# First stage of a graph network: all 25 chunks written out, eight buffers for four, loads and stores in pairs

## The chip, the cores and the metric

The kernel runs on one core of a Trainium2 chip. A core has TensorE (PE), VectorE (DVE), ScalarE (ACT), GpSimd (POOL) and SyncE (SP); here SP does no arithmetic, it only issues transfers between the chip's memory (HBM) and the core. The metric is the device time of one execution in microseconds (us), as a median over runs.

## What is computed (reference, cut)

Two layers of a graph network on 6250 nodes with 256 features. The whole first layer begins with this, and only this part is touched by the change:

```python
xn = _layernorm(x, axis=-1)                 # x: (6250, 256)
h = (x @ W).reshape(N, H, C)                # here x is xn, W is (256, 256), H = 4 heads
a_src = jnp.einsum('nhc,hc->nh', h, att_src)
a_dst = jnp.einsum('nhc,hc->nh', h, att_dst)
...                                         # edge softmax over 106250 edges, segment_sum
x = x + _L0_gnn_ref(xn, ...) + _L0_mix_ref(xn[None], ...)[0]
x = x + _L0_ffn_ref(_layernorm(x, axis=-1)[None], ...)[0]
...                                         # second layer, the same kinds of stages
```

## The kernel before, in words

The program is a row of stages with a barrier between them. The first, `front0`, is the one in question. It cuts the nodes into 25 chunks of 250 rows (`CHUNKS`, `CH`), and a chunk lies as 125 partitions of two rows. For each chunk `u`:

- SP loads its rows into a slot of `xt` (`load`; `rows_dma` makes two transfers of it, 112 partitions and 13).
- DVE takes mean and variance (`ln_stats`, L150 to L155), POOL raises the variance to the power -0.5 (L285), DVE makes the bias of the normalization (`finish`, L343).
- ACT normalizes into `xn` (`normalize`, L396). PE transposes (`transposes`, L436), ACT copies the transposed chunk to a slot of `xnT` (`turn`, L404), PE multiplies by the weights (`products`, L446), and ACT copies the product to a slot of `hrow` and its last eight columns to `adst_all` (`rows`, L412 and L413).
- SP stores `xnT` to HBM and `hrow` to the table `tab0` (`store`: three transfers).

Every fourth chunk from the eighth on (u = 7, 11, 15, 19, 23) DVE also cuts the logits of eight tiles into three bf16 parts (`split`, L353 to L356), in the one buffer `parts`, and SP writes these to `dst_tab` (`store_dst`). A split waits until an earlier `store_dst` has landed (semaphore `s_tb`), as it overwrites that buffer.

`xt`, `xnT` and `hrow` have four slots each. `chunks_unrolled` writes chunks 0 to 11 out, runs 12 to 23 in a loop of three turns of four chunks, with addresses from registers, and writes chunk 24 out. All five engines have this loop. The order on SP is written by hand, and its queue is in order: in the step of chunk `u` it waits for the slot, issues the load of `u`, in every fourth step a `store_dst`, and then the store of chunk `u - 5`. The engines meet by semaphores: `s_xn` counts normalized chunks, `s_hrow` copied half chunks, `s_dp` finished parts. The statistics of chunk `u` wait for the normalization of chunk `u - 2` (`s_xn`), as the scales have two slots. Three pieces of DVE work come once: `fold` (u = 1), `floats` (u = 5), `relative` (u = 8).

Of the kernel before, what the change touches and what calls it, by code (L numbers as in the profile page):

```python
# [25 lines left out]
C = 256  # L26
# [141 lines left out]
def front0(env, acc, den, iota, adst_all):  # L168
# [7 lines left out]
    with ExitStack() as ctx:  # L176
# [6 lines left out]
        xt = sb("xt", [R, 4, 2, C])  # L183
# [3 lines left out]
        xnT = sb("xnT", [128, 4, 2, CH])  # L187
        hrow = sb("hrow", [R, 4, 2, TAB0])
# [14 lines left out]
        s_x = [sem(f"f0_x{i}") for i in range(4)]  # L203
# [5 lines left out]
        with nc.Block() as block:  # L209
            @block.sync  # L210
            def _(sp):
                def load(u, s):
                    rows_dma(sp, xt[:, s, :, :], x_v[u], s_x[s])
# [82 lines left out]
            def _(v):  # L296
# [64 lines left out]
                def step(u, s, lo, hi):  # L361
                    v.wait_ge(s_x[s], (u // 4 + 1) * 32)
                    if lo >= 2:
                        v.wait_ge(s_xn, u - 1)
# [2712 lines left out]
```

## Time and profile before

| what | us |
|---|---|
| median of 3 runs (3237.02 to 3240.03) | 3238.55 |
| the profiled execution, its own time | 3240.04 |
| its span in the trace | 3238.3 |
| first stage in the trace (first load issued to first transfer of the next stage) | 2.28 to 111.99 |
| chunks 12 to 23, start of statistics of 12 to that of 24 | 54.40 to 96.25 |

The span is the time from the first to the last instruction; 1.7 us of the execution lie outside it. The stages follow one another, so that time saved in the first stage comes off the end, as long as the others stay as they are. A line of the trace names the line of the kernel, the engine, the operation and its tiles; "SPq" is the time that SP needs to issue a transfer, not that of the transfer; what stands in brackets is the idle time of the engine ahead of it and what ended it. In the table by stretches the columns are the stretch, its length, the busy time (and count) of PE, PEld (weight loads), DVE, ACT and POOL, the granted PE clock (1.00 is 2.4 GHz), the mean busy share of the 16 transfer engines, and GB/s.

### The profile page before, as it was taken

The numbers are of one execution on the slowest core, as the hardware profiler recorded it, in microseconds if no ns is written. First come the engines' busy times: TensorE is split into PE (matmuls) and PEld (weight loads), VectorE is DVE, ScalarE is ACT, GpSimd is POOL, SyncE is SP. The second block draws the span as 40 slices with busy tenths as digits, with TensorE's granted clock in tenths as the row PEclk, the third lists the DMA queues.
The fourth block names the chain that finished last, engine by engine and source line by source line (L and its number), as shares of the span: only waits on it lengthen the run. The fifth ranks groups of instructions, "written<-read, shape, count | busy, mean of one in ns | idle before, by whom it ended". The sixth has DMA issues, their size and how long they took to land. (4 is left out here: it accounts for less than half of the span.)

```text
span 3238.3 us, 77721 instructions
## 1 busy us (share of the span) xinstructions
PE 2751.8 (85%) x21804; PEld 2114.4 (65%) x21804; DVE 2280.9 (70%) x6670; ACT 1449.5 (45%) x4676; POOL 1823.1 (56%) x1962
## 2 busy tenths in 40 slices
PE   6678788777778788699997999999999999888498
PEld 4466666666666666588886565555555556577387
DVE  5577777777777777666665777777777777768422
ACT  5333333333333236533332566666666666158122
POOL 3577777777777731011112777777777777611254
PEclk9788888988988889899997999999999999999699
DMA  6544444444444557633232444444444444346121
GB/s 186 171 114 111 113 113 116 113 113 113 113 111 113 134 128 199 173 89 87 80 91 86 116 119 117 116 117 117 117 117 119 117 113 125 96 121 191 53 56 46
DMA packets 247977, 375.72 MB, mean 116 GB/s; under 512 B 90414, under 2 KB 154502, under 8 KB 247658
## 3 DMA queue, kind: packets, MB, share of 16 engines
q0 software_dynamic: 89712, 230.26, 25.9%
q1 hardware_dynamic: 156378, 140.84, 15.7%
q10 hardware_dynamic: 1696, 2.62, 0.2%
q14 instruction: 139, 1.14, 0.1%
q8 instruction: 52, 0.85, 0.1%
HBM read 310.75 MB, written 62.84 MB: 115 GB/s over the span
## 5 line engine op out<-in xcount | busy, mean ns | idle before, releaser
L593 POOL DMA_INDIRECT e_rows<-tab,e_ix x750 | 708.9, 945 | 231.3 <-issue 227.6
L2019 POOL DMA_INDIRECT e_rows<-tab,e_ix x660 | 624.0, 945 | 203.9 <-issue 189.4
L1019 PE MATMUL e_pU<-e_ohp,e_rows 128*128 128x128 f32 x3340 | 509.4, 319 | 5.3 <-DVE e_ohp L867 5.2
L1019 PEld LDWEIGHTS e_pU<-e_ohp,e_rows 128*128 128x128 f32 x3340 | 474.0, 228 | 23.5 <-issue 6.2
L2188 DVE TENSOR_TENSOR e_msg<-e_pW,e_rows 128x384 f32<-128x384 f32 x834 | 422.4, 548 | 0.0
L2251 PE MATMUL e_pU<-e_msg,e_oh 128*32 128x128 f32 (+1 forms) x6672 | 371.3, 310 | 20.5 <-DVE sum L2144 20.5
L2251 PEld LDWEIGHTS e_pU<-e_msg,e_oh 128*32 128x32 f32 x6672 | 245.8, 112 | 168.4 <-issue 122.2
L2237 PE MATMUL e_pW<-e_w,e_hT 64*128 64x256 f32 x1668 | 315.4, 429 | 46.3 <-DVE e_msg L2188 40.0
L702 ACT COPY e_ohT<-e_pT 64x640 bf16<-64x640 bf16 x167 | 114.6, 686 | 522.5 <-PE e_pT L1000 497.5
L2186 DVE TENSOR_TENSOR e_msg<-e_pW,e_rows 128x256 f32<-128x256 f32 x417 | 175.3, 420 | 178.6 <-PE e_pW L2237 152.5
L1000 PE MATMUL e_pT<-e_identB,e_oh 128*64 128x128 bf16 x835 | 85.6, 241 | 232.0 <-DVE e_oh L494 203.5
L867 DVE TENSOR_TENSOR e_ohp<-window,e_p 128x1280 f32<-128x1280 f32 x167 | 245.7, 1471 | 0.1
L1718 POOL TENSOR_TENSOR m_rn<-m_ve,m_mhalf 125x2 f32<-125x2 f32 x50 | 45.6, 911 | 330.2 <-DVE m_ve L155 330.2
L2237 PEld LDWEIGHTS e_pW<-e_w,e_hT 64*128 64x128 f32 x1668 | 144.5, 189 | 131.4 <-DVE e_msg L2188 61.3
L1000 PEld LDWEIGHTS e_pT<-e_identB,e_oh 128*64 128x64 bf16 x835 | 58.6, 120 | 240.3 <-issue 238.7
L2072 ACT COPY e_us<-e_pU 96x512 f32<-96x512 f32 x139 | 80.9, 582 | 285.6 <-PE e_pU L2251 258.0
L2019 POOL DMA_INDIRECT e_rows<-tab,src x174 | 164.6, 946 | 70.9 <-issue 62.6
L2274 PE MATMUL e_pKV<-e_wkv,ffn_norm 128*125 128x512 f32 x400 | 191.5, 601 | 0.0
L817 DVE TENSOR_TENSOR sum<-sum,e_pU 64x128 f32 x334 | 95.5, 286 | 117.9 <-issue 103.8
L1891 PE MATMUL m_pH<-m_xnT,m_w 128*128 128x250 f32 x800 | 175.4, 377 | 3.5 <-DMA m_w<-in_L_ffn_W 3.5
L1904 PE MATMUL m_pO<-m_w,m_hT 128*125 128x256 f32 x800 | 176.7, 379 | 0.0
L2083 ACT ACTIVATE e_pKV<-e_pKV 125x64 f32<-125x64 f32 x800 | 165.5, 237 | 3.2
(457 smaller groups left out, 5596.7 us busy)
## 6 DMA issues: line engine op xcount, KB each, us to landing
e_rows<-tab,e_ix POOLq DMA_INDIRECT x1410
xnT<-f_xnT SPq DMA_DIRECT2D x25, 250.0 KB, 3.1
e_xk<-xnT SPq DMA_DIRECT2D x25, 250.0 KB
xnT<-b_xT SPq DMA_DIRECT2D x25, 250.0 KB, 3.0
m_xnT<-xnT SPq DMA_DIRECT2D x25, 250.0 KB
xnT<-m_xT SPq DMA_DIRECT2D x25, 250.0 KB, 2.9
ffn_norm<-xnT SPq DMA_DIRECT2D x25, 250.0 KB
tab<-f_hrow SPq DMA_DIRECT2D x25, 227.5 KB
```

The costliest lines, as they stand in the source:

```text
L593: nc.gpsimd.indirect_dma_start(out=rows[:, s, j, :], out_offset=None, in_=env["tab0"], in_offset=bass.IndirectOffsetOnAxis(ap=at[:, j:j + ...
L867: nc.vector.tensor_tensor(out=ohp[:, s % 3, :, :, :], in0=eq.unsqueeze(2).broadcast_to([P, GT, H0, W]), in1=p[:, s % 3, :, :].unsqueeze(3) ...
L1019: nc.tensor.matmul(pU[:, s % 2, 2 * W * k:2 * W * (k + 1)], rows[:, s, j, 128 * k:128 * k + 128], ohp[:, s % 3, j, 2 * k:2 * k + 2, :], st ...
L1891: last = nc.tensor.matmul(pH[:, f // 2, (f % 2) * CH:(f % 2 + 1) * CH], w1[:, j, k, 128 * c:128 * c + 128], xnT[:, s, k, :], start=k == 0, ...
L1904: last = nc.tensor.matmul(pO[:, t * C:(t + 1) * C], hT[:, s % 2, f, t * R:t * R + R], w2[:, f, :], start=f == 0, stop=f == NF - 1)
L2019: nc.gpsimd.indirect_dma_start(out=rows[:, r % PER, j, :], out_offset=None, in_=env["tab1"], in_offset=bass.IndirectOffsetOnAxis(ap=at[:, ...
L2083: last = nc.scalar.activation(head, head, ACT.Square, accum_out=(ssk, ssv)[b][:, t, h:h + 1])
L2186: nc.vector.tensor_tensor(out=m[:, :, 0:8:7, :], in0=wa[:, :, :, 0, :], in1=x0, op=ALU.mult)
L2188: last = nc.vector.tensor_tensor(out=m[:, j, 1:7, :].rearrange("p (b q) c -> p b q c", b=2), in0=wa[:, j, :, 1:2, :].broadcast_to([P, 2, 3 ...
L2237: last = nc.tensor.matmul(region(i)[:, n, :], hT[64 * n:64 * n + 64, r % 2, i, :], w2[64 * n:64 * n + 64, :], start=True, stop=True)
L2251: last = nc.tensor.matmul(u8[:, 0:8:2, :] if c == 0 else u8[:, 1:2 + 2 * c:2 * c, :], oh[:, r % 2, ST * i + j, c, :], m[:, 0:4, :] if c == ...
L2274: last = nc.tensor.matmul(pKV[0:R, :], xk[:, k, t * R:t * R + R], wkv[:, k, HID * b:HID * b + HID], start=k == 0, stop=k == 1)
```

## The change

`chunks_in_line` replaces `chunks_unrolled`: all 25 chunks are written out on all five engines, and no addresses come from registers. `xt`, `xnT` and `hrow` have eight slots (`RING0`). A load brings two chunks (0, 1 and 24 still come alone), so there are 14 loads in place of 25, with five semaphores in turn. A store takes two chunks: four transfers (`xnT` is stored in two halves `k`) where two chunks took six. The first five loads (eight chunks) are issued at once, ahead of the transfers of `destinations`. After that SP issues load `n` and then the store of chunks `2n - 10` and `2n - 9`; after chunk 24's load the rest of the stores follow. The compute steps are the same instructions in the same order.

```diff
-def chunks_unrolled(eng, body):
-    for u in range(12):
-        body(u, u % 4, u, u)
-    with eng.Fori(3, (CHUNKS - 1) // 4) as k:
-        for r in range(4):
-            body(k * 4 + r, r, 12, CHUNKS - 2)
-    body(CHUNKS - 1, (CHUNKS - 1) % 4, CHUNKS - 1, CHUNKS - 1)
+RING0 = 8
+
+def chunks_in_line(body):
+    for u in range(CHUNKS):
+        body(u, u % RING0)
...
-        xt = sb("xt", [R, 4, 2, C])
+        xt = sb("xt", [R, RING0, 2, C])
...
+        loads = [(0,), (1,)] + [(u, u + 1) for u in range(2, CHUNKS - 1, 2)] + [(CHUNKS - 1,)]
+        load_of = {u: n for n, us in enumerate(loads) for u in us}
+        s_x = [sem(f"f0_x{i}") for i in range(5)]
...
-                def load(u, s):
-                    rows_dma(sp, xt[:, s, :, :], x_v[u], s_x[s])
+                def load(n):
+                    u, m = loads[n][0], len(loads[n])
+                    if u >= RING0:
+                        sp.wait_ge(s_xn, u + m - RING0)
+                    rows_dma(sp, xt[:, u % RING0:u % RING0 + m, :, :].rearrange("p u t c -> p u (t c)"),
+                             x_v[u:u + m].rearrange("u p t c -> p u (t c)"), s_x[n % 5])
...
-                def store(u, s):
-                    sp.wait_ge(s_xnT, u + 1)
-                    sp.dma_start(env["xnT_d"][0][:, :, bass.ds(u * CH, CH)], xnT[:, s, :, :]).then_inc(s_sx[s], 16)
-                    sp.wait_ge(s_hrow, 2 * u + 2)
-                    rows_dma(sp, tab_v[u], hrow[:, s, :, :], s_st[s])
+                def store(u, m):
+                    i = u // 2 % 4
+                    sp.wait_ge(s_xnT, u + m)
+                    for k in range(2):
+                        sp.dma_start(env["xnT_d"][0][:, k, u * CH:(u + m) * CH].rearrange("p (u n) -> p u n", u=m),
+                                     xnT[:, u % RING0:u % RING0 + m, k, :]).then_inc(s_sx[i], 16)
+                    sp.wait_ge(s_hrow, 2 * (u + m))
+                    rows_dma(sp, tab_v[u:u + m].rearrange("u p t c -> p u (t c)"),
+                             hrow[:, u % RING0:u % RING0 + m, :, :].rearrange("p u t c -> p u (t c)"), s_st[i])
...
-                def step(u, s, lo, hi):
-                    if lo >= 4:
-                        sp.wait_ge(s_xn, u - 3)
-                    load(u, s)
-                    if lo >= 10 and s == 1:
-                        store_dst(u - 5, u - 9, 4)
-                    elif lo == 9:
-                        store_dst(4, 0, 4)
-                    if lo == 3:
-                        destinations()
-                    if lo == 5:
-                        sp.wait_ge(s_c, 1)
-                        turned("src", srcI, s_src)
-                    if lo >= 5:
-                        store(u - 5, (s - 5) % 4)
-                chunks_unrolled(sp, step)
+                for n in range(5):
+                    load(n)
+                destinations()
+                sp.wait_ge(s_c, 1)
+                turned("src", srcI, s_src)
+                for n in range(5, len(loads)):
+                    load(n)
+                    if n >= 8 and n % 2 == 0:
+                        store_dst(2 * n - 12, 2 * n - 16, 4)
+                    store(2 * n - 10, 2)
                 sp.wait_ge(s_zp, 1)
                 sp.dma_start(env["dst_tab"][N:NPAD, :], zpad[:, :]).then_inc(s_zp, 16)
+                store(CHUNKS - 7, 2)
+                store_dst(16, 12, 4)
+                store(CHUNKS - 5, 2)
                 store_dst(20, 16, 4)
-                for u in range(CHUNKS - 5, CHUNKS):
-                    store(u, u % 4)
+                store(CHUNKS - 3, 2)
+                store(CHUNKS - 1, 1)
                 store_dst(24, 20, 5)
...
-                    if lo >= 7 and s == 3:
+                    if u >= 7 and u % 4 == 3:
                         v.wait_ge(s_hrow, 2 * u - 6)
-                        split(2 * u - 14, 8, 8 * u - 56 if lo >= 11 else None)
+                        split(2 * u - 14, 8, 8 * u - 56 if u >= 11 else None)
```

How the order moves on SP, in the middle of the stage. In the rows below, "ISA" is an instruction that sets a register or waits, `f_xt` are the loaded rows, `xnT` and `tab` the two stores, `dst_tab` the parts; `f0_xn`, `f0_xnT`, `f0_hrow` and `f0_dst_parts` are the semaphores `s_xn`, `s_xnT`, `s_hrow` and `s_dp`. Before, one turn of the loop has four such steps; this is the one with a `store_dst`:

```order
L95 ISA [waits f0_xn]
L95 DMA f_xt<-in_x 112x512
L96 ISA
L96 DMA f_xt<-in_x 13x512
L95 ISA [waits f0_dst_parts]
L95 DMA dst_tab<-f_parts 112x4x24
L96 ISA
L96 DMA dst_tab<-f_parts 13x4x24
L229 ISA [waits f0_xnT]
L229 DMA xnT<-f_xnT 256x1x250
```

Now, in the same part of the stage, one load, one `store_dst` and one store stand for two chunks:

```order
L94 DMA f_xt<-in_x 112x2x512 [waits f0_xn]
L95 DMA f_xt<-in_x 13x2x512
L94 DMA dst_tab<-f_parts 112x4x24 [waits f0_dst_parts]
L95 DMA dst_tab<-f_parts 13x4x24
L236 DMA xnT<-f_xnT 128x2x250 [waits f0_xnT]
L236 DMA xnT<-f_xnT 128x2x250
L94 DMA tab<-f_hrow 112x2x520 [waits f0_hrow]
L95 DMA tab<-f_hrow 13x2x520
```

Behind a `store_dst` and its load there is now the store of a pair, whose second half waits for a later chunk's rows.

The second place is SP at the end of the stage, where the `store_dst` of the parts that DVE cut at u = 19 stands. Before, it is in the loop, right behind the load of chunk 21 (the rows shown above). Now it comes after the last load (chunk 24), two pair stores and the padding:

```order
L94 DMA f_xt<-in_x 112x512 [waits f0_xn]
L95 DMA f_xt<-in_x 13x512
L236 DMA xnT<-f_xnT 128x2x250 [waits f0_xnT]
L236 DMA xnT<-f_xnT 128x2x250
L94 DMA tab<-f_hrow 112x2x520 [waits f0_hrow]
L95 DMA tab<-f_hrow 13x2x520
L258 DMA dst_tab<-f_zpad 64x12 [waits f0_pad]
L236 DMA xnT<-f_xnT 128x2x250 [waits f0_xnT]
L236 DMA xnT<-f_xnT 128x2x250
L94 DMA tab<-f_hrow 112x2x520 [waits f0_hrow]
L95 DMA tab<-f_hrow 13x2x520
L94 DMA dst_tab<-f_parts 112x4x24 [waits f0_dst_parts]
```

The row `tab` ahead of this `store_dst` waits for the rows of chunk 19.

The third place is DVE at u = 23, now:

```order
L349 SCALAR_TENSOR_TENSOR f_rn<-f_mv,f_rn 125x2 [waits f0_rstd]
L352 COPY stats<-f_rn 125x4
L359 CAST f_parts<-dst_logits 125x8x4 [waits f0_store_dst,f0_hrow]
L362 TENSOR_TENSOR f_rest<-dst_logits,f_parts 125x32
L359 CAST f_parts<-f_rest 125x8x4
L362 TENSOR_TENSOR f_rest<-f_rest,f_parts 125x32
L359 CAST f_parts<-f_rest 125x8x4
L149 BN_STATS f_bn<-f_xt 125x6 [waits f0_xn,f0_x3]
```

Before, the same instructions stand there with the two waits on register instructions (L350, L353) ahead of the first of them; `f0_store_dst` is `s_tb`, and the last row is chunk 24's statistics.

## Rows read from the trace of the kernel before

**Rows 1.** The page: busy time of each engine, share of the span, instructions.

```profile
PE 2751.8 (85%) x21804; PEld 2114.4 (65%) x21804; DVE 2280.9 (70%) x6670; ACT 1449.5 (45%) x4676; POOL 1823.1 (56%) x1962
```

**Rows 2.** Table by stretches: whole stage, chunks 12 to 23, one loop turn.

```profile
54.40:96.25 41.85, 32.23 (x142) 22.35 (x141) 19.61 (x99) 26.81 (x84) 8.29 (x12) 0.96 0.77 220
64.54:78.50 13.96, 10.50 (x48) 7.15 (x48) 6.24 (x33) 8.54 (x27) 2.76 (x4) 1.00 0.77 218
2.28:111.00 108.72, 71.96 (x308) 53.27 (x308) 55.67 (x233) 58.31 (x176) 35.98 (x63) 0.94 0.68 196
```

**Rows 3.** Waits, 54 to 96: who for whom, us in total, times, longest.

```profile
DVE f_bn L150 <- DMA f_xt<-in_x: 16.2, 11, 2.8
```

**Rows 4.** Timeline (start, length), DVE and ACT, chunks 10 and 11, written out.

```profile
46.34 0.75 DVE L150 BATCH_NORM_STATS2 f_bn<-f_xt 125x6 f32<-125x256 f32 x2 [0.99 <-ACT f_xn L396]
...
47.82 1.09 ACT L396 ACTIVATE f_xn<-f_xt,f_rn 125x256 f32<-125x256 f32 x2 [0.43 <-DVE f_rn L343]
...
49.01 0.75 DVE L150 BATCH_NORM_STATS2 f_bn<-f_xt 125x6 f32<-125x256 f32 x2 [1.03 <-ACT f_xn L396]
```

**Rows 5.** Timeline, SP, in the loop: first and last of 22 issues.

```profile
64.54 0.35 SPq L95 DMA_DIRECT2D f_xt<-in_x  x1
...
78.50 0.35 SPq L95 DMA_DIRECT2D f_xt<-in_x  x1
```

**Rows 6.** Timeline, SP, written-out part: issues close behind one another.

```profile
26.07 0.33 SPq L95 DMA_DIRECT2D tab<-f_hrow  x1
...
28.37 0.61 SPq L95 DMA_DIRECT2D tab<-f_hrow  x1
...
29.48 0.78 SPq L95 DMA_DIRECT2D f_xt<-in_x  x1
```

**Rows 7.** Transfers: issues, count, KB, median us to landing.

```profile
xnT<-f_xnT SPq DMA_DIRECT2D x12, 250.0 KB, 3.1
dst_tab<-f_zpad SPq DMA_DIRECT2D x1, 1.5 KB, 2.6
```

**Rows 8.** Timeline, DVE, entry into the loop, and chunk 8.

```profile
37.67 0.75 DVE L150 BATCH_NORM_STATS2 f_bn<-f_xt 125x6 f32<-125x256 f32 x2 [0.23 <-issue]
...
53.70 0.18 DVE L353 CAST f_parts<-f_rest 125x32 bf16<-125x32 f32 x1 [0.43 <-issue]
54.40 0.75 DVE L150 BATCH_NORM_STATS2 f_bn<-f_xt 125x6 f32<-125x256 f32 x2 [0.52 <-issue]
```

**Rows 9.** Timeline, DVE, chunk 15 with its split.

```profile
64.08 0.75 DVE L150 BATCH_NORM_STATS2 f_bn<-f_xt 125x6 f32<-125x256 f32 x2 [1.40 <-DMA f_xt<-in_x]
...
66.02 0.18 DVE L353 CAST f_parts<-dst_logits 125x32 bf16 x1 [0.19 <-issue]
...
67.06 0.18 DVE L353 CAST f_parts<-f_rest 125x32 bf16<-125x32 f32 x1
```

**Rows 10.** Timeline, ACT, chunk 21's step: normalization to last copy.

```profile
90.90 1.09 ACT L396 ACTIVATE f_xn<-f_xt,f_rn 125x256 f32<-125x256 f32 x2 [2.13 <-DVE f_rn L343]
...
92.94 0.19 ACT L413 COPY dst_logits<-f_pH 125x8 f32 x1
```

**Rows 11.** Timeline, PE: after idle times, and at the stage's end.

```profile
46.29 0.65 PE L436 MATMUL f_pT<-ident,f_xn 125*128 125x125 f32 x4 [2.48 <-ACT f_xn L396]
47.18 3.32 PE L446 MATMUL f_pH<-f_wga,f_xnT 128*125 128x264 f32 x8 [0.25 <-ACT dst_logits L413]
51.13 1.95 PE L446 MATMUL f_pH<-f_wga,f_xnT 128*125 128x264 f32 x8
...
77.93 0.65 PE L436 MATMUL f_pT<-ident,f_xn 125*128 125x125 f32 x4 [1.71 <-ACT f_xn L396]
78.73 2.04 PE L446 MATMUL f_pH<-f_wga,f_xnT 128*125 128x264 f32 x8 [0.15 <-ACT dst_logits L413]
...
99.67 2.05 PE L446 MATMUL f_pH<-f_wga,f_xnT 128*125 128x264 f32 x8 [0.15 <-ACT dst_logits L413]
101.98 3.75 PE L446 MATMUL f_pH<-f_wga,f_xnT 128*125 128x264 f32 x16
```

More of the change, by code:

```diff
@@ L186, in front0 @@
                                  sb("rn", [R, 2, 2, 2]), sb("mhalf", [R, 2]))
-        xnT = sb("xnT", [128, 4, 2, CH])
-        hrow = sb("hrow", [R, 4, 2, TAB0])
+        xnT = sb("xnT", [128, RING0, 2, CH])
+        hrow = sb("hrow", [R, RING0, 2, TAB0])
         st = sb("st", [QB, NB, GE], I32)
@@ L281, in _, with step @@
                     pool.drain()
-                def step(u, s, lo, hi):
+                def step(u, s):
                     hold(pool, s_var, u + 1)
@@ L291, in step @@
                         nc.gpsimd.memset(den[:, n * ZC:end], 0.0)
-                chunks_unrolled(pool, step)
+                chunks_in_line(step)
                 pool.drain()
@@ L381, in step @@
                         split(2 * CHUNKS - 10, 10, 32 * 5)
-                chunks_unrolled(v, step)
+                chunks_in_line(step)
             @block.scalar
@@ L398, in normalize, with turn @@
                     last.then_inc(s_xn, 1)
-                def turn(u, s, lo):
-                    if lo >= 4:
-                        hold(act, s_sx[s], (u // 4) * 16)
+                def turn(u, s):
+                    if u >= RING0:
+                        hold(act, s_sx[s // 2], (u // RING0) * 32)
                     hold(act, s_T, u + 1)
@@ L405, in turn, with rows @@
                       .then_inc(s_xnT, 1)
-                def rows(u, s, lo):
-                    if lo >= 4:
-                        hold(act, s_st[s], (u // 4) * 32)
+                def rows(u, s):
+                    if u >= RING0:
+                        hold(act, s_st[s // 2], (u // RING0) * 32)
                     for t in range(2):
@@ L412, in rows, with step, transposes @@
                         nc.scalar.copy(hrow[:, s, t, :], pH[0:R, t, 0:TAB0])
[L413 to L424 removed]
+                        nc.scalar.copy(adst_all[:, 2 * u + t:2 * u + t + 1, :], pH[0:R, t:t + 1, C:C + 8]).then_inc(s_hrow, 1)
+                def step(u, s):
+                    normalize(u, s)
+                    if u >= 1:
+                        turn(u - 1, (s - 1) % RING0)
+                    if u >= 2:
+                        rows(u - 2, (s - 2) % RING0)
+                    if u == CHUNKS - 1:
+                        turn(u, s)
+                        rows(u - 1, (s - 1) % RING0)
+                        rows(u, s)
                         act.drain()
[L426 removed]
+                chunks_in_line(step)
             @block.tensor
             def _(pe):
[L430 removed]
+                def transposes(u, s):
                     pe.wait_ge(s_xn, u + 1)
[L432 removed]
+                    if u >= 2:
                         pe.wait_ge(s_xnT, u - 1)
@@ L438, in transposes, with products @@
                     last.then_inc(s_T, 1)
-                def products(u, s, lo):
+                def products(u, s):
                     pe.wait_ge(s_xnT, u + 1)
                     for t in range(2):
-                        if lo >= 1:
+                        if u >= 1:
                             pe.wait_ge(s_hrow, 2 * u + t - 1)
                         for k in range(2):
-                            last = nc.tensor.matmul(pH[0:R, t, 0:C + 8], xnT[:, s % 4, k, t * R:t * R + R], wga[:, k, :],
+                            last = nc.tensor.matmul(pH[0:R, t, 0:C + 8], xnT[:, s, k, t * R:t * R + R], wga[:, k, :],
                                                     start=k == 0, stop=k == 1)
@@ L457, in ranges, with step @@
                     last.then_inc(s_row, 1)
-                def step(u, s, lo, hi):
-                    if lo == 7:
+                def step(u, s):
+                    if u == 7:
                         ranges()
-                    transposes(u, s % 2, lo)
-                    if lo == 1:
+                    transposes(u, s % 2)
+                    if u == 1:
                         pe.wait_ge(s_wga, 1)
-                    if lo >= 1:
-                        products(u - 1, (s - 1) % 4, lo - 1)
-                    if lo == CHUNKS - 1:
-                        products(u, s, lo)
-                chunks_unrolled(pe, step)
+                    if u >= 1:
+                        products(u - 1, (s - 1) % RING0)
+                    if u == CHUNKS - 1:
+                        products(u, s)
+                chunks_in_line(step)
 def window_loop(env, iotaW, one_pass, dma_sems, groups, sems, width, bases):
```

43 lines of the change are left out of this document (14 added, 29 removed).

## The prediction

> **What bounds the kernel now.** I read the page first, then the table by stretches, then the waits and timelines of the first stage. By the page [rows 1] PE is busiest over the whole execution, but that mean comes from later stages, which the change leaves alone. The change can only be worth what the first stage loses, so all that follows is about 109 us of 3238 [rows 2].
>
> In that stage, chunks 12 to 23 take 41.85 us [rows 2], 3.49 us each, and no engine is full: DVE works 19.6 us of it, ACT 26.8, PE 32.2, the transfer engines 0.77 of it. The waits name the lack: DVE stands 16.2 us, in 11 pieces, waiting for loaded rows [rows 3].
>
> How fast would a chunk go with its rows there? In the written-out part chunks 10 and 11 have their rows, and their statistics start at 46.34 and 49.01 [rows 4]: 2.67 us apart. That is a ring of dependences: statistics and scale until ACT starts (47.82 less 46.34, 1.48 us), normalization 1.09 us, a hand-over of 0.1 us, and only then the statistics of the chunk after next, since the scales have two slots. More slots for rows don't shorten this ring, so 2.67 us is the floor.
>
> Why are the rows late? SP's loop turn runs from 64.54 to 78.50 [rows 5] with 22 issues (eight for loads, twelve for stores, two for parts) in 13.96 us, 0.63 us an issue slot. The issue shown takes 0.35 us of its slot; between issues lies register work. The waits show none for SP in this stretch: SP issues without pause, and its 13.96 us for four chunks are the 3.49 us. Loads stand in line behind stores there.
>
> **The change part by part.**
>
> *Fewer issues.* Four chunks need 12 issues for loads and stores (14 with parts) in place of 20 (22). In the written-out part an issue takes 0.33 us when the queue is free [rows 6]; two issued close behind others took 0.61 and 0.78. Even at 0.78 fourteen issues are 10.9 us, against 4 x 2.67 = 10.7 for the ring; at the mean of the three rows, 0.57, they are 8.0. So SP stops being the limit. How long a pair's issue takes the trace doesn't show: bounds 0.33 (as one) and 0.78, I take the middle. A rule of the Trainium skill speaks against this step: "DMA: Bandwidth & Descriptors", section "Issuing engines are not separate DMA queues", says that the time a sequencer needs to initiate a transfer is usually small relative to the transfer itself. For one transfer the trace agrees (0.35 us against 3.1 us to landing [rows 5, 7]); for 22 in a row it doesn't, as they fill the turn. By the rule the slots would not be the limit and the pairing would return nothing; by the row they are.
>
> *Eight slots.* The load of chunks u and u+1 stands on SP behind the store of chunk u-9, where the load of u stood behind that of u-6. A pair is 0.5 MB; even at twice the 3.1 us that a 250 KB transfer needs to land [rows 7] it is there several chunks early. So the 16.2 us of waits go, of which part lay beside the ring anyway. The price of the work that moves to the beginning (two extra chunks ahead of `destinations`) I put at nothing: what it delays is used by `floats` far later, at u = 5, and only chunks 0 and 1, which are loaded first as before, are waited for in the beginning; if `destinations` came late, all of u = 5 would move, and I keep 1 us for that in the range.
>
> *No loop.* At the entry DVE idled 0.43 and 0.52 us for nothing but issue, where the written-out chunk 8 has 0.23 in the same place [rows 8]: 0.95 - 0.23 = 0.7 us saved. Inside the loop the register work on DVE lies beside ACT's work, except around the splits.
>
> *Split steps.* Chunk 15: statistics at 64.08, last part from 67.06 for 0.18 us [rows 9], 3.16 us. Two issue gaps of 0.2 us, one of them shown, fall away without registers, and 0.23 us to the next statistics come on top [rows 8]: 3.00 us in place of 2.67, for u = 15, 19 and 23. The split begins 1.55 us after its step's statistics (66.02 - 64.08 - 0.39).
>
> So without any new wait chunks 12 to 23 take 9 x 2.67 + 3 x 3.00 = 33.0 us. Gain: 41.85 + 0.7 - 33.0 = **9.5 us**.
>
> *The moved `store_dst`.* This is the term that takes half of it back. The split of u = 23 overwrites `parts` and so waits until the `store_dst` of u = 19's parts has landed (the rows on DVE in the order above). Before, that was issued right behind the load of chunk 21, ahead of the store of chunk 16. Now it stands behind the pair store of chunks 18 and 19, which waits for chunk 19's copies. ACT makes these at the end of chunk 21's step, 2.23 us after normalization 21 begins (92.94 + 0.19 - 90.90 [rows 10]); normalization 21 begins 2.67 - 1.48 = 1.19 us before the statistics of 23. Counting from those: copies done at 1.05; two issues of the table at 0.4 each and a first part of 0.4 to 2.3; the second part issued then lands 2.6 us later, as the small padding transfer did [rows 7], at 4.9. The split could have begun at 1.55. That is a stall of 3.35 us (bounds: 2.3, where the parts land as soon as the table's 0.51 MB ahead of them are through, at 220 GB/s [rows 2] from 1.5 on, 3.8 - 1.55; and 4.7, with 0.78 us for every other issue and 3.1 us to landing). Queued behind the waiting instruction on DVE are the statistics of chunk 24 and the bias of 23, so ACT and PE wait with it.
>
> The same order holds at u = 15 and 19, where a load stands between too: chunk 9's copies are done 3.71 us after the statistics of 12 (1.48 + 2.23), the second part is issued some 2 us later and lands at 8.3 (with the same 2.6 us) to 9.1 (0.97 MB of table and load at 220 GB/s from 4.7 on), and the split needs them 3 x 2.67 + 1.55 = 9.56 after. Just in time: 0.2 us each, bounds 0 and 1.
>
> *PE behind the stall.* Counted from the statistics of 23, normalization 22 begins at 1.48 and the products behind it end some 4 us later (1.09, the copies, 2.04), at 5.5. The split ends 1.45 us behind 4.9, and normalization 23 is done 1.48 + 1.09 us behind that, at 8.9: PE idles 3.4 us. After 2.48 us idle the eight products took 3.32 us in place of 2.04, after 1.71 us they took 2.04 [rows 11]. From products to the next products it was then 3.95 us (47.18 to 51.13) where the end of the stage has 2.31 (99.67 to 101.98). The end is a chain through PE, so + 1.6 us, bounds 0 and 2.
>
> *Sum.* -9.5 + 3.35 + 0.4 + 1.6 = **-4.1 us**. Bounds of this case: -9.5 + 2.3 = -7.2 and -9.5 + 4.7 + 2 + 2 = -0.8. Against the profiled execution (3240.04, that is the span and 1.7 us) this gives 3235.9; the median lies 1.5 us below that execution, so I predict **3234.4 us**, between 3231 and 3238.
>
> **The rivals.**
>
> *A: the wait at u = 23 doesn't come*, because the small store lands sooner or SP is ahead. For it: the parts are tiny and the loads are over by then. Against it: the order on SP is fixed, and chunk 19's copies alone come at 1.05 us. If it holds, 9.5 us are gained: 3229.0.
>
> *B: the rows come no faster.* Then the transfers, not the issues, set the 3.49 us, and the loop stage keeps its pace: 0.7 us gained, 3.35 + 1.6 lost, 3238.55 + 4.25 = 3242.8. This is where the rule above would lead. For it: the share of 0.77 is high, and at 2.67 us per chunk it would have to be 0.77 x 3.49 / 2.67 = 1.0 if all chunks came at that pace. Against it: loads now run far ahead, so that part of the work falls into the 54 us before, and once they are out, about at chunk 17, only stores are left (each chunk moves about 250 KB three times: load, `xnT`, table), two thirds of the bytes.
>
> *C: pairs cost the transfer engines more*, for instance by jumping between two places 256 KB apart. Place: chunks 12 to 23; price: per chunk whatever exceeds 2.69 us (0.77 x 3.49). Against it: the runs of bytes (2048 and 2080 at a time, 1000 in `xnT`) are the same as before. It makes the kernel measurably slower from 3.67 us per chunk on, (41.85 + 0.7 + 6.5 - 5.0) / 12, a third more than now: 3245 and over.
>
> **How the numbers follow.** A change under 0.2% (6.5 us) can hardly be told from none in a measurement of this kernel. Chances: my case 0.60, A 0.20, B 0.12, C 0.08. My case reaches beyond 6.5 us at its favourable end (0.06), A nearly always (0.18): faster 0.24. B stays within 0.2%: same 0.69. C with 0.07: slower. The range takes in my case with the shifts of the beginning and A, and a little towards B: 3228.5 to 3240.5.
>
> **What would show it.** Right: in the trace after, DVE has no waits for loaded rows beyond u = 1; statistics 2.67 us apart between u = 12 and 23 except behind splits; one idle time of about 3 us on DVE ahead of the split of u = 23, ended by the transfer of the parts or shown as a wait on SP's side, and slow products behind it; SP pauses between its issues, mostly for ACT's copies. Wrong: if SP still issues without pause, or waits for rows stay (B); if the split of u = 23 starts 1.55 us after its statistics (A). The forecast also fails if a later stage moves by itself, which nothing in these rows suggests.

## The result, and the profile after

The changed kernel is slower, not faster: median 3247.55 us of 15 runs (3241.60 to 3251.11) against 3240.03 for the kernel before (15 runs), a ratio of 1.0022 [1.0015, 1.0029]. One of the runs of before took 6484.75 us, twice the others, and the ratio leaves it out (the other 14 have a median of 3239.70). In a second series on another chip it was 3243.61 (11 runs) against 3239.83, 1.0015 [1.0006, 1.0024]. So it loses 3.8 to 7.5 us where 4.1 were forecast to be gained; the range (up to 3240.5) doesn't hold it. The profiled execution took 3244.49 us, span 3242.3; it lies below 11 of the 15, and what follows shows 4.5 of the 7.5 us.

The work is the same, so the page moves little beside [rows 1]:

```profile
PE 2761.5 (85%) x21804; PEld 2125.8 (66%) x21804; DVE 2281.6 (70%) x6670; ACT 1448.0 (45%) x4676; POOL 1823.4 (56%) x1962
```

PE is busy 9.7 us longer with the same number of instructions: some of its work ran at the lower clock (0.921 on average in place of 0.925). Most of that, 7.4 us, lies in `edges0`, which is only 1.4 us longer. Where the span grew shows when it is cut at the first product of each stage (start and length in us):

| stage | starts before | starts after | length before | length after |
|---|---|---|---|---|
| first stage | 0 | 0 | 111.26 | 111.19 |
| `edges0` | 111.26 | 111.19 | 1074.40 | 1075.76 |
| `back0`, `ffn0` | 1185.66 | 1186.95 | 585.51 | 585.61 |
| `edges1` | 1771.17 | 1772.56 | 1092.55 | 1091.27 |
| `back1` | 2863.72 | 2863.83 | 138.69 | 141.64 |
| `ffn1` | 3002.41 | 3005.47 | 235.85 | 236.85 |

Two things need an explanation: the first stage gained nothing (-0.07), and the stages behind it, untouched by the change, lost 4.1 us, 2.95 of them in `back1` (second layer, 139 us).

**First stage.** The timeline of DVE after, the lines that answer to [rows 4, 8, 9]:

```profile
52.88 0.75 DVE L149 BATCH_NORM_STATS2 f_bn<-f_xt 125x6 f32<-125x256 f32 x2 [0.24 <-issue]
55.55 0.75 DVE L149 BATCH_NORM_STATS2 f_bn<-f_xt 125x6 f32<-125x256 f32 x2 [0.99 <-ACT f_xn L402]
...
60.89 0.75 DVE L149 BATCH_NORM_STATS2 f_bn<-f_xt 125x6 f32<-125x256 f32 x2 [0.99 <-ACT f_xn L402]
64.41 0.18 DVE L359 CAST f_parts<-dst_logits 125x32 bf16<-125x32 f32 x1 [1.84 <-DMA dst_tab<-f_parts]
65.87 0.75 DVE L149 BATCH_NORM_STATS2 f_bn<-f_xt 125x6 f32<-125x256 f32 x2 [0.23 <-issue]
...
77.47 0.18 DVE L359 CAST f_parts<-dst_logits 125x32 bf16<-125x32 f32 x1 [1.46 <-DMA dst_tab<-f_parts]
...
92.20 0.18 DVE L359 CAST f_parts<-dst_logits 125x32 bf16<-125x32 f32 x1 [3.50 <-DMA dst_tab<-f_parts]
...
93.66 0.75 DVE L149 BATCH_NORM_STATS2 f_bn<-f_xt 125x6 f32<-125x256 f32 x2 [0.23 <-issue]
```

Statistics come 2.67 us apart and never wait for loaded rows, as forecast; the 16.2 us of [rows 3] are gone. But all three splits (u = 15, 19 and 23) wait for the last store of parts to land, where one was forecast to. The waits of the same stretch say it in one line, and the second shows SP pausing for ACT, which it did not do in this stretch before:

```profile
DVE f_parts L359 <- DMA dst_tab<-f_parts: 6.8, 3, 3.5
```

```profile
SPq L94 <- ACT dst_logits L419: 16.2, 6, 4.3
```

Why late? SP's timeline of the turn ahead of the split of u = 15 (it answers to [rows 5, 6]), and the table by stretches for the time until that split begins:

```profile
56.62 0.34 SPq L94 DMA_DIRECT2D tab<-f_hrow  x1
56.99 0.44 SPq L95 DMA_DIRECT2D tab<-f_hrow  x1
57.48 0.99 SPq L94 DMA_DIRECT2D f_xt<-in_x  x1
58.51 0.46 SPq L95 DMA_DIRECT2D f_xt<-in_x  x1
59.01 0.35 SPq L94 DMA_DIRECT2D dst_tab<-f_parts  x1
59.41 0.47 SPq L95 DMA_DIRECT2D dst_tab<-f_parts  x1
```

```profile
56.60:64.40 7.80, 7.13 (x36) 5.35 (x36) 3.34 (x18) 6.50 (x20) 2.07 (x3) 1.00 0.97 241
```

The second transfer of the parts is issued 0.8 us later than forecast (the third issue of this burst takes 0.99 us, more than the 0.78 of [rows 6]). The parts have landed when the split starts at 64.41, 5.0 us after that issue began, where 2.6 stood in the forecast. Meanwhile the transfer engines are 0.97 busy. A pair's table and load, 1 MB, were issued ahead of the 23 KB of parts; but 7.80 us at 241 GB/s are 1.88 MB, so other stores of pairs were under way too: `xnT` issued before (52.59), `xnT` and table issued behind the parts (59.91 and 61.95).

**`back1`.** Here the timelines of SP and PE show the loss. First the kernel before, one step of the stage's loop, then the same step after:

```profile
2878.32 0.35 SPq L95 DMA_DIRECT2D out_nodes<-b_yy  x1
...
2880.08 0.55 SPq L2391 DMA_DIRECT2D values<-xnT  x1
...
2883.68 1.99 PE L2513 MATMUL b_pB<-mix_g,values 128*125 128x256 f32 x8 [0.71 <-DMA values<-xnT]
```

```profile
2879.20 1.10 SPq L94 DMA_DIRECT2D out_nodes<-b_yy  x1
...
2881.65 0.55 SPq L2397 DMA_DIRECT2D values<-xnT  x1
...
2885.41 3.33 PE L2519 MATMUL b_pB<-mix_g,values 128*125 128x256 f32 x8 [1.55 <-DMA values<-xnT]
```

Counted from the stage's first product, this step begins 0.8 us later already (the store shown at 15.4 us in place of 14.6). SP's store ahead of the load then takes 1.10 us in place of 0.35, so that `values` is issued at 17.8 us in place of 16.4; PE waits 1.55 us for it in place of 0.71; and then the eight products take 3.33 us in place of 1.99. The granted clock tells why, in the last column but two of the table by stretches (first the changed kernel, then the kernel before): 0.58 over those products, near the lower level of 1.2 GHz, where before it was 1.00. At the end of these eight products the stage is 2.96 us behind, its whole loss.

```profile
2885.40:2888.50 3.10, 3.09 (x8) 2.46 (x9) 2.60 (x9) 2.69 (x5) 0.00 (x0) 0.58 0.79 231
...
2863.83:3005.47 141.64, 116.73 (x801) 107.66 (x801) 103.97 (x292) 104.93 (x226) 28.39 (x41) 0.92 0.63 182
```

```profile
2883.70:2885.60 1.90, 1.90 (x9) 1.68 (x10) 1.66 (x5) 1.48 (x4) 0.46 (x1) 1.00 0.80 224
...
2863.72:3002.41 138.69, 114.58 (x800) 105.74 (x801) 104.35 (x292) 105.55 (x229) 28.03 (x41) 0.94 0.65 186
```

What takes SP 1.10 us there? In the table of transfers, cut to those 1.6 us of the kernel after, a third kind of queue shows up:

```profile
q8 instruction: 1, 0.02, 3.6%
```

By the page it has 52 packets in 0.85 MB over the whole execution, 16 KB each: by its name an engine's program, brought from memory as it runs.

```profile
q8 instruction: 52, 0.85, 0.1%
```

In the kernel before the same piece comes 11 us after the stage's first product, while SP waits between two bursts of issues (2874.5 to 2876.0); after, it comes 15 us after it, on top of the issue. Over the whole trace of before, 10 of the 13 issues of SP and ACT longer than 0.85 us overlap a packet of q8, and 20 of the other 1301; in the changed kernel it is 10 of 22 and 23 of 1247. So a long issue often goes with a packet, but a packet doesn't always make an issue long. The experiments below show whose program it is.

### The profile page after: what moved, and what is told of

It is laid out like the page before. It is cut to its first block and busy times, and to the rows that moved or that the text cites. A ratio compares the mean times of both kernels' runs of the same rounds, so it can differ in the third digit from the quotient of the medians.

```text
span 3242.3 us, 77336 instructions
## 1 busy us (share of the span) xinstructions
PE 2761.5 (85%) x21804; PEld 2125.8 (66%) x21804; DVE 2281.6 (70%) x6670; ACT 1448.0 (45%) x4676; POOL 1823.4 (56%) x1962
## 3 DMA queue, kind: packets, MB, share of 16 engines
q1 hardware_dynamic: 155727, 140.84, 15.7%
## 5 line engine op out<-in xcount | busy, mean ns | idle before, releaser
L1025 PE MATMUL e_pU<-e_ohp,e_rows 128*128 128x128 f32 x3340 | 518.9, 323 | 5.4 <-DVE e_ohp L873 5.4
L1025 PEld LDWEIGHTS e_pU<-e_ohp,e_rows 128*128 128x128 f32 x3340 | 483.2, 232 | 23.3 <-DVE e_ohp L873 5.8
```

What stands on the lines that cost most here:

```text
L1025: nc.tensor.matmul(pU[:, s % 2, 2 * W * k:2 * W * (k + 1)], rows[:, s, j, 128 * k:128 * k + 128], ohp[:, s % 3, j, 2 * k:2 * k + 2, :], st ...
```

## Experiments

The theory for the first stage (S): the gain is there, and the one buffer for the parts takes it back. Rivals: the rows come no faster in truth, or pairs cost something themselves. For the later stages (P): writing the loop out makes PE's program 191 instructions longer (13432 to 13623, counted in the compiled programs), its pieces arrive at other moments, and in `back1` one meets a store of SP. Rivals: it is the other engines' code, an earlier end of the first stage is always lost later, or chance in one execution. The table has all runs; "first" and "back1" are from the profiled execution, "before" is the kernel before on the same chip. One execution can mislead: the profiled one has the lowest time of its kernel for e4 and e5 and the highest for e2 and e6, so that sizes are better taken from the medians.

| kernel | first | back1 | median | before | ratio |
|---|---|---|---|---|---|
| before | 111.26 | 138.69 | 3240.03 | | |
| after | 111.19 | 141.64 | 3247.55 | 3240.03 | 1.0022 [1.0015, 1.0029] |
| after_again | 111.20 | 138.71 | 3243.61 | 3239.83 | 1.0015 [1.0006, 1.0024] |
| e1_two_parts | 102.54 | 145.97 | 3239.25 | 3240.25 | 0.9993 [0.9984, 1.0001] |
| e2_written_out | 107.84 | 147.82 | 3241.28 | 3240.25 | 1.0002 [0.9994, 1.0011] |
| e3_before_shifted | 121.17 | 143.59 | 3255.51 | 3240.25 | 1.0046 [1.0034, 1.0058] |
| e4_after_shifted | 112.18 | 138.89 | 3245.09 | 3240.25 | 1.0017 [1.0008, 1.0026] |
| e5_after_pe_shifted | 111.59 | 137.97 | 3240.51 | 3239.83 | 1.0009 [1.0000, 1.0018] |
| e6_before_pe_shifted | 116.47 | 147.15 | 3248.41 | 3239.83 | 1.0029 [1.0017, 1.0040] |
| e7_parts_pe_shifted | 101.93 | 142.33 | 3234.09 | 3239.83 | 0.9981 [0.9972, 0.9990] |
| e8_parts_first | 104.40 | 143.98 | 3237.08 | 3239.96 | 0.9991 [0.9982, 1.0000] |
| e9_parts_first_pe_shifted | 104.15 | 138.63 | 3233.38 | 3239.96 | 0.9981 [0.9972, 0.9990] |
| e10_eight_single | 107.65 | 143.37 | 3240.04 | 3239.96 | 1.0002 [0.9993, 1.0011] |
| e11_single_two_parts_pe | 102.43 | 141.28 | 3234.10 | 3239.65 | 0.9981 [0.9972, 0.9990] |

### The first stage

**Two buffers for the parts** (e1): the changed kernel, its splits writing in turn into two buffers with a semaphore each.

```diff
-        parts, ... = sb("parts", [R, 10, 3, H0], BF16), ...
+        parts, ... = sb("parts", [R, 2, 10, 3, H0], BF16), ...
...
-                    if stored is not None:
-                        v.wait_ge(s_tb, stored)
+                    if j >= 2:
+                        v.wait_ge(s_tb[j % 2], 32 * (j // 2))
```

> The changed kernel with two buffers for the parts, used in turn, so that a split waits for the store before the last and no longer for the last. Theory S (the splits' waits took the first stage's gain): in the trace the splits of u = 15, 19 and 23 begin about 1.55 us after their step's statistics (in the changed kernel 3.5, 3.1 and 5.2), PE doesn't idle for 3.7 us ahead of the last products, and the stage ends some 8 to 9 us earlier than in the changed kernel (2.0 + 1.6 + 3.6 of waits, 1.7 of slow products); the median goes from 3247.5 to about 3239. Rival (the stage is bound by its transfers, the waits only show it): the waits turn up elsewhere, on loaded rows or at the stage's last store, and the stage ends less than 2 us earlier: 3246. Whatever slows the later stages stays in both.

All three waits are gone and the first stage ends at 102.54, 8.7 us earlier than in either kernel. S stands: the gain was there. The timeline of DVE has every fourth chunk 11.06 us apart (three times 2.67, and 3.04 with a split):

```profile
64.62 0.75 DVE L149 BATCH_NORM_STATS2 f_bn<-f_xt 125x6 f32<-125x256 f32 x2 [0.23 <-issue]
...
75.68 0.75 DVE L149 BATCH_NORM_STATS2 f_bn<-f_xt 125x6 f32<-125x256 f32 x2 [0.23 <-issue]
...
86.73 0.75 DVE L149 BATCH_NORM_STATS2 f_bn<-f_xt 125x6 f32<-125x256 f32 x2 [0.23 <-issue]
```

But the median, 8.3 us below the changed kernel's, lies only 1 us below that of before: `back1` took 145.97 in the profiled execution, 7.3 more than before.

**Another order in place of a buffer** (e8): one buffer; SP issues each store of parts ahead of the load or pair store behind which it stood.

```diff
                 for n in range(5, len(loads)):
-                    load(n)
                     if n >= 8 and n % 2 == 0:
                         store_dst(2 * n - 12, 2 * n - 16, 4)
+                    load(n)
                     store(2 * n - 10, 2)
...
+                store_dst(16, 12, 4)
                 store(CHUNKS - 7, 2)
-                store_dst(16, 12, 4)
                 store(CHUNKS - 5, 2)
```

> The changed kernel with one buffer for the parts, where SP issues each store of parts ahead of the load (or of the last pair store) behind which it stood; nothing else moves. Theory: the splits waited because the parts' small transfer stood in line behind a pair's load and table, about 1 MB. Then the first of the three stores of parts in question leaves SP at about 57.5 us in place of 59.0 and lands by 61.5 in place of 64.35, before its split of u = 15 begins (62.6): no wait there and at u = 19, at most 0.7 us at u = 23, first stage 102.5 to 103.5 us, as with two buffers (102.54). Rival: the parts land 4.5 us or more after their issue whatever stands ahead; then the wait at u = 15 stays over 0.5 us and the first stage is above 105. Execution by the theory 3234 to 3240, where the stage back1 still loses its time.

The waits at u = 15 and 23 are gone, that at u = 19 stays:

```profile
76.10 0.18 DVE L359 CAST f_parts<-dst_logits 125x32 bf16<-125x32 f32 x1 [1.47 <-DMA dst_tab<-f_parts]
```

The first stage ends at 104.40, 0.9 us over the range expected. The table by stretches shows the difference between the two places, the busy share of the transfer engines (last column but one) while the parts travel:

```profile
56.60:64.40 7.80, 7.11 (x36) 5.47 (x36) 4.87 (x25) 6.49 (x22) 2.07 (x3) 1.00 0.66 154
68.00:77.40 9.40, 8.49 (x43) 6.42 (x41) 4.86 (x26) 7.35 (x25) 2.07 (x3) 1.00 1.06 310
```

At 0.66 the parts are there before the split of u = 15 begins; at full share they need some 5 us from the end of their issue (70.99) even ahead of their load. So a place in the queue is not all of it: what is already under way seems to count too.

**Written out, nothing else** (e2): the kernel before without its loop, with four buffers and single transfers.

```diff
-    for u in range(12):
+    for u in range(CHUNKS):
         body(u, u % 4, u, u)
-    with eng.Fori(3, (CHUNKS - 1) // 4) as k:
...
```

> The kernel before with its loop written out and nothing else: four buffers, single loads and stores, the old order on SP. Theory S with SP as the old limit: without the loop's register work SP's issue slots shrink from 0.63 us, chunks 12 to 23 come 2.7 to 3.1 us apart, no split waits for a store, and the first stage gains 5 to 9 us. If later stages are slower by where their code lies (theory P), they are so here too, by the same some 7 us, since TensorE's, VectorE's and ScalarE's code is as long as in the changed kernel: 3238 to 3242 in all. If P is false: 3231 to 3235. Rival (SP isn't the limit, loads are late for their transfers): chunks stay 3.4 to 3.5 us apart, the stage gains under 2 us.

The first stage gains 3.4 us with the 22 issues for four chunks unchanged, less than the 5 to 9 expected and more than the rival's 2: the chunks are 3.18 us apart on average. SP's timeline has 23 issues from the first to the second of these rows, 0.55 us each, as the register work between them is gone:

```profile
62.71 1.00 SPq L91 DMA_DIRECT2D f_xt<-in_x  x1
...
75.48 1.00 SPq L92 DMA_DIRECT2D f_xt<-in_x  x1
```

DVE still waits for loaded rows (13.4 us where [rows 3] have 16.2):

```profile
DVE f_bn L146 <- DMA f_xt<-in_x: 13.4, 10, 2.4
```

PE's program is as long here as in the changed kernel (13623 instructions), and the later stages lose here too: `back1` takes 147.82, and the median is 1 us above before in spite of these 3.4.

**Eight buffers without pairs** (e10): the changed kernel with loads and stores of one chunk.

```diff
-        loads = [(0,), (1,)] + [(u, u + 1) for u in range(2, CHUNKS - 1, 2)] + [(CHUNKS - 1,)]
+        loads = [(u,) for u in range(CHUNKS)]
...
-                for n in range(5, len(loads)):
-                    load(n)
-                    if n >= 8 and n % 2 == 0:
-                        store_dst(2 * n - 12, 2 * n - 16, 4)
-                    store(2 * n - 10, 2)
+                for u in range(RING0, CHUNKS):
+                    load(u)
+                    if u >= 14 and u % 4 == 2:
+                        store_dst(u - 10, u - 14, 4)
+                    store(u - RING0, 1)
```

> The changed kernel with eight buffers but loads and stores of one chunk at a time (per chunk two transfers for the load, one for xnT, two for the table, as before). Theory that issues bind: in the version that is only written out SP issued without a pause at about 0.53 us each, so 22 issues for four chunks are 11.7 us against 11.06 for the ring with a split; SP stays the limit, if barely: DVE waits for rows again between u = 12 and 23, 1 to 6 us in all, and chunks 12 to 23 take 35 to 37 us. Rival, that slots alone do it: no wait for rows, 2.67 us from statistics to statistics apart from splits, and, as a single load and table stand ahead of the parts, at most 0.5 us of wait at u = 15 and 19: chunks 12 to 23 take 33 to 37 us of which only u = 23 is a wait (2 to 3.5 us). First stage 105 to 109 by either.

The theory that issues bind falls: no wait for loaded rows in this stretch, and SP waits 9.8 us in it. The rival holds but for its bound on u = 19 (0.5 us at most), so that chunks 12 to 23 take 37.74 us. With one buffer for the parts, single transfers are 3.5 us better than pairs (107.65 against 111.19), likely, though not shown by itself, because less stands ahead of the parts: no wait at u = 15, but 1.47 and 2.88 us at the other two:

```profile
DVE f_parts L357 <- DMA dst_tab<-f_parts: 4.3, 2, 2.9
```

**Without pairs, two buffers for the parts** (e11; the edits of e10 and e1 together, with the idle instructions on PE described below).

> Eight buffers, transfers of one chunk, two buffers for the parts, and the 65 idle instructions on PE: all but the pairing of the change, with both causes of loss removed. Theory that slots and the written-out code alone give the gain: chunks 12 to 23 take 33 to 33.5 us as with pairs and two buffers, the first stage 101.5 to 103 us (with pairs 101.93 and 102.54), execution 3231 to 3236. Rival, that fewer issues matter once nothing else waits: SP with 22 issues for four chunks (11.7 us at 0.53) falls behind the ring's 11.06, DVE waits for rows or the stage's end waits for the last stores, first stage 104 to 106.

Chunks 12 to 23 take 33.15 us, what the prediction had worked out as 33.0 without a wait, with 22 issues for four chunks:

```profile
53.38:86.53 33.15, 28.71 (x141) 21.23 (x139) 19.75 (x100) 26.13 (x81) 8.27 (x12) 1.00 0.79 234
```

The first stage ends at 102.43; with pairs it was 102.54 and 101.93. So the pairs bring nothing: eight slots and the written-out code do it all (eight slots with the loop kept were not run). SP waits only 2.7 us between 54 and 96 us: it just suffices, and in these 33 us it issues 53 transfers where the loop had 66, as loads run ahead. Pairs do cost the transfer engines something: over the same twelve chunks they are 0.93 busy at 253 GB/s in e1 (53.57 to 86.73) and 0.79 at 234 here, some 9% more busy time per byte, which cost no time there.

### The later stages

**All engines' code moved** (e3, e4). Idle instructions (a wait for a semaphore that has long been reached, and an empty instruction) are put in so that all later code lies, relative to the pieces, as in the other kernel: 191 on PE and 62 to 89 on DVE, ACT and SP in the kernel before (e3), 65 on PE and 1 to 66 on the others in the changed one (e4).

> The kernel before with idle instructions (waits on semaphores that have long been met) in places of the first stage where an engine waits anyway: 191 on TensorE, 89 on VectorE, 62 on ScalarE, 62 on SP, so that all later code lies as far from the start of a block of 128 instructions as in the changed kernel (TensorE: of 256). Theory P (the later stages lose by where their code lies): the first stage ends within 1 us of the kernel before, the later stages lose, and the median is some 7 us above that of the kernel before, 3247. Rival (the later stages lose for another reason, or by chance in the one execution profiled): no change, 3240.

> The changed kernel with idle instructions in the first stage (65 on TensorE, 39 on VectorE, 66 on ScalarE, 66 on SP, 1 on GpSimd), so that all later code lies again as in the kernel before, exactly one block of 128 (TensorE 256) further on, or as far. Theory P: the first stage stays as in the changed kernel and the later stages get back what they lost, 3247.5 less some 7: 3240 to 3241, the same as the kernel before. Rival: 3247, as the changed kernel.

`back1` follows the place of the code: 143.59 in the kernel before once shifted, 138.89 in the changed kernel shifted back. But the idle instructions cost 9.9 us of first stage in e3, where 1 had been expected at most (some 0.11 us each on PE, worked out from e6 below), and e4's median, which had been expected to equal that of before, is still 4.8 us above it, of which its first stage is only 0.9. What the rest is stays open.

**PE's code alone** (e5 changed kernel, e6 kernel before, e7 two buffers for the parts, e9 the other order), the idle instructions at PE's very start:

```diff
             def _(pe):
+                for _ in range(65):
+                    hold(pe, s_zp, 1)
```

(191 in e6.) after_again is the changed kernel unaltered, beside them on the same chip.

> The changed kernel with 65 idle instructions on PE at its very start, while it waits for the first chunk anyway; nothing else moves. PE's later code then lies in memory as it did in the kernel before, relative to pieces of 256 instructions, and the other engines' code as in the changed kernel. Theory P (PE's code arrives from memory in pieces of 16 KB, and in the stage of the second layer that follows the edges, back1, one piece arrives just as SP issues the store ahead of a load that PE waits for): the piece arrives some 11 us after that stage's first product and not some 15 us, no SP issue there takes 1.1 us or more, no eight products of that stage but the first take over 2.3 us, and the stage takes 138.5 to 139.5 us in place of 141.64; first stage within 0.5 us of 111.19; execution 2 to 4 us below the changed kernel. Rival Q (it is the code of all engines, or of SP): the stage still takes 141 us or more.

> The kernel before with 191 idle instructions on PE at its very start, so that PE's later code lies as in the changed kernel, and the others' as before. They take about 13 us from 2.4 us on (69 ns each by the run with all engines shifted), so PE's first transposes come about 2 us late. Theory P: the stage back1 takes 141 us or more where it took 138.69, with a piece of PE's code about 15 us after its first product and an SP issue of 1 us or more there; execution 3 to 7 us above the kernel before, of which 1 to 2 in the first stage. Rival Q: back1 stays at 138.5 to 139.5, execution 1 to 2 us above.

> The changed kernel unaltered, once more. If its profiled execution was typical, first stage within 0.5 us of 111.19, back1 between 141 and 142.5 and the median 3244 to 3248. Rival: the profiled execution was a fast one, and the first stage or the stage between varies: first stage over 112.5, or back1 over 143.

Moving PE's program alone moves the piece: 15.2 us after the first product of `back1` in the changed kernel (14.3 in after_again), 11.4 in e5; 11.1 in the kernel before, 15.7 in e6. So q8 is PE's program.

All 14 traces fall into two groups by it. In the eight in which the piece comes 14.3 to 15.7 us after the first product (the changed kernel, after_again, e1, e2, e3, e6, e8, e10) SP's store there takes 1.10 to 2.00 us, and `back1` 138.71 to 147.82. In the six in which it comes at 11.1 to 11.9 us (the kernel before, e4, e5, e7, e9, e11) no issue of SP takes over 0.85 us in the 47 us behind the first product, and `back1` takes 137.97 to 142.33. In e6 SP's store meets it as in the changed kernel, only worse (timeline of SP):

```profile
2883.77 2.00 SPq L95 DMA_DIRECT2D out_nodes<-b_yy  x1
```

and in e5 it doesn't:

```profile
2877.79 0.35 SPq L94 DMA_DIRECT2D out_nodes<-b_yy  x1
```

`back1` takes 147.15 in e6 and 137.97 in e5, each in one execution that lies at an end of its kernel's times. The medians agree in direction and give the size: e5 is 3.1 us below the unaltered kernel and 0.7 above before, with an interval that reaches 1.0000; e6 is 8.6 above before, of which the first stage is 5.2 (PE's first product at 23.05 in place of 13.82; a start of 1 to 2 us late had been expected), 3.4 elsewhere.

after_again limits the story; 141 to 142.5 us had been expected of its `back1`. SP's store takes long there too, and PE waits as long as in the first profile, but the clock stays (timelines of SP and PE, and table by stretches):

```profile
2880.05 1.13 SPq L94 DMA_DIRECT2D out_nodes<-b_yy  x1
...
2886.28 1.99 PE L2519 MATMUL b_pB<-mix_g,values 128*125 128x256 f32 x8 [1.56 <-DMA values<-xnT]
```

```profile
2886.20:2888.20 2.00, 1.92 (x9) 1.70 (x10) 1.65 (x4) 1.53 (x4) 0.00 (x0) 1.00 0.84 242
```

After a wait of 1.55 us the clock fell in one execution, after one of 1.56 us it didn't in another, and without the fall `back1` took 138.71, as in the kernel before. So the late store costs next to nothing by itself; the 3 us come when the clock falls behind PE's wait. In the other seven traces of its group PE waited 1.55 to 2.51 us there, and the eight products behind took 3.3 to 3.6 us. What decides whether the clock falls these runs don't show.

> The version with two buffers for the parts, and the 65 idle instructions on PE. If the two causes found (the wait for the one buffer in the first stage, the place of PE's code in back1) are the two that matter, both gains stand: first stage at 102.5 to 103, back1 at 138.5 to 139.5 in place of 145.97, execution 3230 to 3234, 2 to 3 in a thousand below the kernel before. Rival: the time gained in the first stage is lost in some other place whatever lies where (an earlier start meets other delays): execution 3236 to 3240.

> The same with the 65 idle instructions on PE, a third pair of kernels that differ only in where PE's later code lies. Theory P: 2.5 to 5 us below the one without them, 3231 to 3236, a quarter of a per cent below the kernel before at the middle; first stage the same within 0.5 us; the piece of PE's code comes about 11 us after the first product of back1 and meets no SP issue. Rival Q: no difference over 1.5 us between the two.

Both beat both kernels: 3234.09 and 3233.38, 0.9981 [0.9972, 0.9990] of before. e9 is 3.7 us below e8 on the same chip, e7 some 4.7 below e1 (each taken against its own before). In e7 `back1` still took 142.33: a later piece met another issue of SP (1.33 us, 47.8 us after the first product), and the next products were slow. In e11 none met, and behind one wait of 1.32 us eight products still took 3.49 us (141.28). The place of the code shifts the odds; it doesn't settle each execution.

## Why the prediction was wrong

**Right.** The ring of 2.67 us; no waits for loaded rows; 33.0 us for twelve chunks without new waits (33.15 measured in e11, 11.06 for four chunks in e1); the wait at u = 23, 3.64 us beyond the undisturbed step where 3.35 stood in the sum; the slow products behind it (eight in 3.70 us where [rows 11] have 2.05) and with them 1.74 us on the way from the last statistics to the last split, where 1.6 stood:

```profile
97.17 3.70 PE L452 MATMUL f_pH<-f_wga,f_xnT 128*125 128x264 f32 x8 [0.24 <-ACT dst_logits L419]
```

**Wrong, the term "just in time: 0.2 us each, bounds 0 and 1".** The steps of u = 15 and 19 took 1.98 and 1.59 us more than undisturbed, and that of u = 18, behind the first stall, 0.46 (PE's granted clock was 0.82 from 68.0 to 77.4). The prediction took the landing time of the padding, 2.6 us [rows 7], a transfer at a quiet moment, for parts that stand behind a megabyte at a share of 0.97. Its upper bound priced that megabyte at 220 GB/s; the measured landing, 11.5 us after the statistics of 12, lies past it (9.1), as 1.88 MB moved between 56.6 and 64.4 us. The warning was in its own rival B: if all chunks came at 2.67 us, the transfer engines would be full. It dismissed that for the loads, rightly (twelve chunks at that pace needed a share of 0.79 in e11), and never asked what the full stretches do to the smallest transfer.

**Wrong by omission, the end of the stage.** From the last split to the first product of the next stage 4.49 us passed where before it was 3.71. The pairs alone don't explain it: by DVE's idle time there, 4.47 us against 3.54, e10 has 3.43 and e11 4.52, both without pairs; the cause stays open. Chunk 12 came 0.8 us earlier than forecast, and that was luck: chunk 11 was 1.24 us ahead, for which no term stood, while the entry itself gave 0.28 us of the 0.7 forecast. The sum with its measured terms is -9.5 - 0.8 + 1.98 + 0.46 + 1.59 + 3.64 + 1.74 + 0.78 = -0.11; the first stage measured -0.07, and -4.1 was forecast.

**Wrong, "as long as the others stay as they are".** The prediction named a later stage that moves by itself as a way to fail and saw no row for it. The later stages lost 4.1 us in the profiled execution. About 3 of them are shown to come from where PE's program lies: three pairs on the same chip (e5, e9, and e6 less its first stage) give 3.1 to 3.7 us. The Trainium skill ("Runtime: NRT & Kernel Launch", section "Instruction fetch mechanics") says that an engine's instruction memory is refilled in blocks of 16 KiB, 256 instructions, and that crossing a block is mostly hidden. The size agrees with the 52 packets in 0.85 MB (52 x 256 = 13312 of PE's 13432 instructions). That it is hidden agrees for PE, whose waits in `back1` are for loads and for the stage's start; SP, whose issue took 1.1 to 2.0 us in place of 0.35, did feel it. Each of the three differences is itself known only to some 2 us. Open are the rest of the first series (7.5 us between the medians, 4.5 between the two profiled executions), and single microseconds in `edges0` (+1.4), `edges1` (-1.3) and `ffn1` (+1.0).

**The issues.** The step "SP stops being the limit" came true, but not for the reason given. Of the 0.63 us a slot in [rows 5] the 22 issues take 0.40 on average and 0.24 lie between them. Without the loop a slot was 0.55 us, and with four buffers SP still set the pace (e2: 23 issues in 12.77 us, four chunks in 12.73). With eight buffers 22 issues for four chunks suffice (e10, e11). So eight slots and the written-out code did what the pairs were thought needed for.

## What to carry to other kernels

When a stage is speeded up until the transfer engines are near full, look for the smallest transfer that something waits for: give its source a second buffer rather than a better place in the queue, and price it by the bytes under way, not by its own size. Large pairs make this worse and are worth it only if the issuing engine is shown to be late without them. A change that lengthens a program moves every later piece of it: before a gain or loss of 0.1 to 0.2% is put down to the edit, cut both traces by stage, and shift the code by idle instructions to see what moves with it.

## What the runs showed of the hardware

- Where a piece of PE's program (16 KB, 0.9 to 1.8 us on its queue) met SP's store in `back1`, that issue took 1.10 to 2.00 us in place of 0.35, in eight traces of eight. Over a whole execution most issues that overlap a piece stay short (20 of 30 in the kernel before).
- In the changed kernel the third issue of a burst, behind the two table stores of a pair, took 0.97 to 1.01 us on SP in five of the seven bursts between 50 and 91 us (0.58 and 0.76 in the others), the first of each 0.33 to 0.35.
- 23 KB landed 4.5 us after the end of their issue at a transfer share of 0.97, within 3.5 us at 0.66 (60.06 to the split at 63.51 in e8).
- An idle instruction with its wait takes some 0.11 us on PE, an estimate from e6: (23.05 - 2.4) / 191, as its idle instructions can start at 2.4.
